# The tokens' transpose, a gate matmul half and a projection half placed elsewhere in a pair's second row

### What does this kernel compute?

```python
x = x + pos_emb[:S][None]
w = x.reshape(B, nW, WIN, H, hd)
attn = softmax(einsum('bnqhd,bnkhd->bnhqk', w, w) * scale)
local = einsum('bnhqk,bnkhd->bnqhd', attn, w).reshape(B, S, D)
comp = conv1d(x.transpose(0, 2, 1), conv_w, stride=4) + conv_b        # 64 tokens of the row
gt = concatenate([comp.transpose(0, 2, 1), global_memory], axis=1)    # 128 tokens, keys and values
ga = softmax(einsum('bshd,bghd->bhsg', xm, gt) * scale)
glob = einsum('bhsg,bghd->bshd', ga, gt).reshape(B, S, D)
mix = sigmoid(concatenate([local, glob], -1) @ gate_w + gate_b)
out = (mix * local + (1 - mix) * glob) @ out_w + out_b
```

### Which lines change?

In the odd rows of every pair that has a pair after it, `turn_g` goes from behind `turn_max(b, 1)` to behind `turn_max(b, 3)`, into another PSUM place; half of the first gate matmuls of the row before (`gate_part`, 4 of 8 recorded matmuls) takes the place that it leaves. ScalarE's `copy_gT` and `first_g` follow, from around unit 1 to around unit 3, and GpSimd's `split_g` goes from ahead of `add_pos` to behind `difference`. In all odd rows the first half of the projection goes ahead of `values(b, 5)`, the rest stays. No work is added or removed.

```diff
--- before.py
+++ after.py
@@ -510,8 +510,6 @@
             ahead, nxt, even = b + 3 < NB, b // R + 1 < NP, b % R == 0
             if b + 3 < NB + R:
                 deviations(b + 3)
-            if nxt and not even:
-                split_g(b // R + 1)
             if ahead:
                 add_pos(b + 3)
             if b == NB - 1:
@@ -522,6 +520,8 @@
                 split_w(b + 2)
             if b > 0:
                 difference(b - 1)
+            if nxt and not even:
+                split_g(b // R + 1)
             if nxt and even:
                 split_w(b + 3)
             if b + 1 < NB:
@@ -572,10 +572,10 @@
                                    start=(k == 0), stop=(k == DT - 1))
             mm.then_inc(m.q_made, 1)
 
-        def turn_g(p):
+        def turn_g(p, bank):
             pe.wait_ge(conv_read, p + 1)
             for k in range(DT):
-                mm = pe.transpose(m.misc[:, k * P:(k + 1) * P], gn[:, k * P:(k + 1) * P], m.ident[:])
+                mm = pe.transpose(bank[:, k * P:(k + 1) * P], gn[:, k * P:(k + 1) * P], m.ident[:])
             mm.then_inc(gT_made, 1)
 
         def scores(b, s):
@@ -706,23 +706,31 @@
                                       m.ident[:])
             mm.then_inc(m.nT_made, 1)
 
-        def gate(b, o):
-
-            if b + o == 0:
+        def gate_part(b, o, parts):
+            if b + o == 0 and parts[0] == 0:
                 pe.wait_ge(rest_in, N_REST)
-            for i, c in enumerate((0, 2, 1, 3)):
+            for i in parts:
+                c = (0, 2, 1, 3)[i]
                 pe.wait_ge(att_read, OPR * b + OPR - (i < 2))
                 mm = pe.matmul(gate_place(b, o), gate_w[:, c, o * P:(o + 1) * P], attT[b % 2][:, c, :],
                                start=(i == 0), stop=(i == 2 * DT - 1))
-            mm.then_inc(gate_made, 1)
+            if parts[-1] == 2 * DT - 1:
+                mm.then_inc(gate_made, 1)
+
+        def gate(b, o):
+            gate_part(b, o, range(2 * DT))
+
+        def project_rows(b, n):
+            pe.wait_ge(mixed, b + 1)
+            for k in range(DT):
+                mm = pe.matmul(proj_place(b)[:, n * D:(n + 1) * D], mixT[:, k, n * P:(n + 1) * P], out_w[:, k, :],
+                               start=(k == 0), stop=(k == DT - 1))
+            if n == NT - 1:
+                mm.then_inc(proj_made, 1)
 
         def project(b):
-            pe.wait_ge(mixed, b + 1)
             for n in range(NT):
-                for k in range(DT):
-                    mm = pe.matmul(proj_place(b)[:, n * D:(n + 1) * D], mixT[:, k, n * P:(n + 1) * P], out_w[:, k, :],
-                                   start=(k == 0), stop=(k == DT - 1))
-            mm.then_inc(proj_made, 1)
+                project_rows(b, n)
 
         def turn_c(c, bank):
             pe.wait_ge(ctx_in[c % 2], 16 * (c // 2 + 1))
@@ -761,7 +769,7 @@
         for k in range(DT):
             compress(0, k)
         turn_c(0, whole_out)
-        turn_g(0)
+        turn_g(0, m.misc)
         keep_warm(7)
         pe.wait_ge(kv_in, 2 * 16)
         keys_values(0, whole_out)
@@ -797,7 +805,7 @@
                 if even:
                     turn_w(b + 2, m.misc)
                 else:
-                    turn_g(p + 1)
+                    gate_part(b - 1, 0, range(DT))
             elif last:
                 pe.wait_ge(proj_read, b - 1)
                 cross_queries(1)
@@ -809,17 +817,20 @@
             if old:
                 if (nxt or last) and even:
                     pe.wait_ge(wT_read, b + 3)
-                elif nxt:
-                    pe.wait_ge(gT_read, p + 2)
                 elif last:
                     pe.wait_ge(m.q_read, 2)
-                gate(b - 1, 0)
+                if nxt and not even:
+                    gate_part(b - 1, 0, range(DT, 2 * DT))
+                else:
+                    gate(b - 1, 0)
             values(b, 1)
 
             scores(b, 4)
             turn_max(b, 3)
             if (nxt or last) and even:
                 turn_w(b + 3, side[1])
+            elif nxt:
+                turn_g(p + 1, side[1])
             if more and even:
                 keys_values(b + 1, side[0])
             values(b, 2)
@@ -830,6 +841,8 @@
                 pe.wait_ge(v_read, b + 2)
             if (nxt or last) and even:
                 pe.wait_ge(wT_read, b + 4)
+            elif nxt:
+                pe.wait_ge(gT_read, p + 2)
             queries_scores(b, 5)
             subtract_max(b, 4)
             if old:
@@ -858,6 +871,9 @@
             subtract_max(b, 6)
             if nxt and even:
                 compress(p + 1, 1)
+            elif not even:
+                pe.wait_ge(tanh_done, DT * b)
+                project_rows(b - 1, 0)
             values(b, 5)
 
             if more:
@@ -868,9 +884,10 @@
                     pe.wait_ge(conv_read, p + 2)
                 elif last and even:
                     pe.wait_ge(m.q_read, 1)
+                if even:
+                    project(b - 1)
                 else:
-                    pe.wait_ge(tanh_done, DT * b)
-                project(b - 1)
+                    project_rows(b - 1, 1)
             values(b, 6)
             keys_scores(b, 7)
         cross_scores(0)
@@ -915,12 +932,12 @@
             act.wait_ge(w_stored, 16 * NP)
             act.copy(wp[:, 0, :, r, :], wT[:, :, r, :]).then_inc(w_first, 1)
 
-        def copy_gT(p):
+        def copy_gT(p, bank):
             act.wait_ge(gT_made, p + 1)
             if p > 0:
                 act.wait_ge(g_split, 3 * p)
             act.copy(gT[:].rearrange("p k (x g) -> p k x g", g=G)[:, :, 0:3:2, :],
-                     m.misc[:, 0:DT * P].rearrange("p (k x g) -> p k x g", k=DT, g=G)).then_inc(gT_read, 1)
+                     bank[:, 0:DT * P].rearrange("p (k x g) -> p k x g", k=DT, g=G)).then_inc(gT_read, 1)
 
         def first_g(p):
             act.wait_ge(gT_read, p + 1)
@@ -1013,7 +1030,7 @@
         act.wait_ge(row0_stored, 16)
         load_first_slots(act, ks[0][:, :, 0, :], first_row, K_PARTS, row0_stacked, range(4))
         copy_cT(0, whole_out)
-        copy_gT(0)
+        copy_gT(0, m.misc)
         first_g(0)
         act.wait_ge(pool_set, 9)
         copy_keys_values(0, whole_out)
@@ -1032,15 +1049,11 @@
             copy_max(b, 1)
             if (nxt or last) and even:
                 copy_wT(b + 2, m.misc[:])
-            elif nxt:
-                copy_gT(b // R + 1)
-            elif last:
+            elif last and not even:
                 copy_cross_queries(1)
             exponentials(b, 1)
             if nxt and even:
                 first_w(b + 2)
-            elif nxt:
-                first_g(b // R + 1)
             elif last and not even:
                 first_q(1)
 
@@ -1051,11 +1064,15 @@
             copy_max(b, 3)
             if (nxt or last) and even:
                 copy_wT(b + 3, side[1])
+            elif nxt:
+                copy_gT(b // R + 1, side[1])
             if more and even:
                 copy_keys_values(b + 1, side[0])
             exponentials(b, 3)
             if nxt and even:
                 first_w(b + 3)
+            elif nxt:
+                first_g(b // R + 1)
 
             exponentials(b, 4)
             if more and even:
```

### What does the profiler show before the change?

The page is one execution under the profiler, slowest core; times in us unless marked ns, Lnnn a source line. Parts: engine busy times, 40 slices in busy tenths (PEclk is TensorE's granted clock), DMA queues, the critical chain, the costliest instruction groups (busy, mean ns, idle before and its releaser), DMA issues.

```text
span 1133.5 us, 28590 instructions
## 1 busy us (share of the span) xinstructions
PE 1067.3 (94%) x11089; PEld 917.9 (81%) x11089; DVE 670.9 (59%) x1318; ACT 648.3 (57%) x873; POOL 554.2 (49%) x678
## 2 busy tenths in 40 slices
PE   7889999999999989999998997999999999999996
PEld 7768777777877766787777776889899999999995
DVE  4587887888888887888786886423324222222221
ACT  2456666566666666777776765444455444444441
POOL 5444455353554233444564665367754444444442
PEclk9999999999999999999998999999999999999998
DMA  8663643637445434665667568575432222333222
GB/s 216 172 177 106 156 132 100 178 101 180 107 108 158 104 100 100 186 172 140 150 129 177 124 161 271 123 157 57 43 54 48 47 48 48 49 51 50 49 43 24
DMA packets 174562, 130.22 MB, mean 115 GB/s; under 512 B 60810, under 2 KB 162927, under 8 KB 174432
## 3 DMA queue, kind: packets, MB, share of 16 engines
q1 hardware_dynamic: 155280, 106.79, 36.6%
q0 software_dynamic: 15840, 18.77, 11.7%
q10 hardware_dynamic: 3312, 2.85, 0.9%
HBM read 88.29 MB, written 40.08 MB: 113 GB/s over the span
## 4 chain that ended last, share of the span: by engine, by line
PE 49%; DMA 5%; issue 2%; DVE 2%; ACT 2%; another core or an unknown queue 1%; SPq 1%; POOL 0%; POOLq 0%; ACTq 0%; DVEq 0%
PE ps_scores L1991 22%; PE ps_out L2026 10%; PE ps_turn L1854 3%; PE ps_misc L1886 2%; DMA weights<-q_scr 2%; PE ps_out L1866 2%; PE ps_scores L1841 2%; DMA q_scr<-qp 2%; PE ps_misc L1807 2%; PE ps_turn L1970 1%; PE ps_misc L1874 1%; PE ps_scores L1834 1%; ACT weights L2199 1%; PE ps_misc L1880 1%
## 5 line engine op out<-in xcount | busy, mean ns | idle before, releaser
L1991 PEld LDWEIGHTS ps_scores<-xgT,weights 128*128 128x128 f32 x2240 | 260.2, 192 | 8.7 <-issue 4.0
L1991 PE MATMUL ps_scores<-xgT,weights 128*128 128x128 f32 x2240 | 262.3, 275 | 4.5 <-issue 3.3
L2508 DVE TENSOR_TENSOR gate<-ps_scores,silu 128x512 f32<-128x512 f32 x70 | 48.4, 692 | 243.3 <-ACT silu L2239 218.0
L960 ACT ACTIVATE weights<-ps_scores 128x1024 f32<-128x1024 f32 x128 | 127.1, 1023 | 77.8 <-PE ps_scores L632 61.4
L2239 ACT ACTIVATE silu<-ps_scores 128x512 f32<-128x512 f32 x70 | 41.8, 597 | 202.4 <-PE ps_scores L1991 177.9
L2026 PE MATMUL ps_out<-w2s,gate 128*128 x552 | 130.6, 379 | 0.0
L2232 ACT COPY weights<-weights 128x2048 f32 x68 | 129.9, 1910 | 0.6 <-issue 0.4
L2026 PEld LDWEIGHTS ps_out<-w2s,gate 128*128 128x128 f32 x552 | 99.5, 190 | 10.7
L1133 DVE TENSOR_REDUCE sa_rowmax<-ps_turn 128x8 bf16<-128x1024 f32 x64 | 77.8, 1216 | 35.9 <-PE ps_turn L609 35.9
L965 ACT CAST weights<-ps_scores 8x1024 bf16<-8x1024 f32 x64 | 64.3, 1004 | 51.7 <-PE ps_scores L623 51.6
L1677 POOL DMA_INDIRECT table<-entry,slot_i x64 | 64.9, 1014 | 46.9 <-PE ps_out L1866 17.2
(11 more groups left out here) (332 smaller groups left out, 2129.4 us busy)
## 6 DMA issues: line engine op xcount, KB each, us to landing
weights<-w_scr SPq DMA_DIRECT2D x60, 256.0 KB, 4.1
weights<-q_scr SPq DMA_DIRECT2D x96, 128.0 KB
ks<-w_scr SPq DMA_DIRECT2D x24, 256.0 KB, 3.9
weights<-k_scr SPq DMA_DIRECT2D x48, 120.0 KB
w_scr<-wp SPq DMA_DIRECT2D x7, 768.0 KB, 3.9
q_scr<-qp SPq DMA_DIRECT2D x14, 384.0 KB
weights<-in_w1T SPq DMA_DIRECT2D x10, 512.0 KB
weights<-in_w3T SPq DMA_DIRECT2D x10, 512.0 KB
```

What stands on the lines that cost most here:

```text
L960: act.activation(probs[s % 2][:], m.scores[s % 2][:], ACT.Exp, scale=SCALE).then_inc(exped, 1)
L1991: mm = pe.matmul(h_ps[r % 2][:, j, c, :], weights[:, j, k, c * P:(c + 1) * P], xgT[r % 2][:, k, :], start=(k == 0), stop=(k == DT - 1))
```

### How long did it take before?

| | |
|---|---|
| median of 3 runs | 1128.65 us (1124.96 to 1129.5) |
| the profiled execution, its own time | 1135.29 us |
| its span | 1133.5 us |
| TensorE matmul busy | 1067.3 us, 94% |
| VectorE busy | 670.9 us, 59% |
| ScalarE busy | 648.3 us, 57% |
| GpSimd busy | 554.2 us, 49% |
| mean granted TensorE clock | 0.991 |

### What was expected?

The prediction took the arrival of the tokens' loads, ahead of TensorE's scores, as the bound: seven pairs times 2.8 us make 19.6, less 2, about 17.5 us, so 1146 us, range 1135 to 1154.

### Did it help?

Slower: a run takes 2.2% more time than it did.

The changed kernel takes 1152.52 us (median of 10 runs, 1146.36 to 1157.65), the kernel before in the same comparison 1125.95 us (1123.31 to 1133.78): ratio 1.0222, 95% interval 1.0192 to 1.0253. It is slower: by 26.6 us going by the medians, by 25.0 us going by the ratio, which is not the quotient of the two medians.

A forecast was written before the change was run, and what follows sets the result against it.

The forecast's parts named there:

- What sets the chain: Row 7: GpSimd's split, behind ScalarE's first part after unit 3's exponential, starts near 219.7 us and ends near 222.2.
- The delay of a pair: Row 7: the tokens' store moves from 219.53 to about 222.3 us, 2.8 us later; seven pairs make 19.6 us.
- a quieter queue: At the tokens' store: 2 us taken off in all, for a store leaving when the stack's loads have drained.
- slack: On the tokens' path from split to scores: none to pay for a later start; four waits already took 2.3 us.
- the prediction's sum: Over the block's seven pairs: 19.6 us of later stores less 2 us, about 17.5 us lost.
- nothing caught up: Behind the wait for the loads: in-order TensorE stands, VectorE's and ScalarE's next scores come behind it, so no delay is recovered.
- The filled gaps: TensorE's small waits in odd rows: pieces win some tenths of a microsecond a row, but nothing back in these rows.
- The prediction's strongest rival: Store and loads take some 3 us less of 11.7; gaps give about 0.5 us per odd row: about 1124 us; no separate chance.

### Why was the prediction right in direction and in the wait, and short in size?

**The main cause.** The loss is the later start of the tokens' path, and nothing else that the change does. That path is a chain with little slack: transpose on TensorE, copy and first bfloat16 part on ScalarE, the split into the other parts on GpSimd, a store to DRAM and six loads, for which TensorE waits ahead of the next pair's first scores against the tokens. With these pieces put back to their early places, and the halved gate and projection kept, the kernel took 1124.5 us against 1126.49 us before; with them late and gate and projection whole it took 1151.63 us, about the changed kernel's 1152.52 us. TensorE's wait for the tokens' loads is 2.3 us before, 24.7 us after, and 5.0 us with the tokens put back. Of the 26.0 us lost some 17 us are the late tokens and some 9 us are TensorE's lower clock behind the new pauses.

**What sets the chain.** The prediction put the start of GpSimd's split behind ScalarE's first part, and that behind the exponential of the row's unit 3. The trace agrees: the exponential at 228.33 us, the first part at 229.25, the split at 229.83 after 1.22 us of idle time, the store at 232.34 as the split ends. The store, which in the kernel before had waited for its turn in the queue behind other loads, now waits for the split. GpSimd's place is one cause by itself: with the transpose, the copy and the first part early and only the split left behind `difference` the kernel took 1135.19 us and TensorE waited 14.0 us; its ratio to the kernel before, 1.005, has an interval of 1.0015 to 1.0085.

**The delay of a pair.** The prediction took it from row 7 alone: the tokens' store 2.8 us later, less about 0.3 us for a quieter queue. Counted from the store of the pair's own operand parts (the stack) to the tokens' store, the six later pairs took 18.3 to 20.9 us before, 19.7 on average, and 23.1 to 24.0 after, 23.2 on average: 3.5 us later. Row 7's store was the latest of the six before (20.9 us), so the pair that was looked at showed the smallest delay, 2.2 us. From the tokens' store to the scores it was 11.3 us on average over seven pairs after, and 12.1 us in the four pairs before that waited at all, so that stretch was about 0.8 us shorter. The two errors nearly cancel, 2.7 us against 2.5. Three of the seven pairs had not waited for their loads before, so there was some slack after all for a part of the delay. With the clock held up the kernel took 1143.2 us: 16.7 us more than before, where seven times 2.7 us would be 18.9 us and the prediction's sum was 17.5 us. That the two are so close is in part luck. What the prediction said of the work behind the wait held: nothing caught up, for from the scores to the next stack store a pair took 16.5 us in the four pairs before that waited, and 16.5 us with the clock held up.

**The filled gaps.** The prediction said that the waits of TensorE which the halves of gate and projection fill give nothing back, since the arrival of the loads sets the end of the row. With the halves the waits for ScalarE in the block are 5.4 us instead of 13.0, and the wait for the loads is 24.7 us instead of 20.2. So 4.5 of the 7.6 us came back as a longer wait; the times, 1152.52 and 1151.63 us, can't be told apart, and a gain of a few microseconds would not show in them.

**The step that was missing: what the pause does to the clock.** The prediction priced a pause at its own length and the slower matmuls behind it at nothing. Behind the pause of 2.87 us ahead of row 8's scores the granted clock stayed at 1.00 for a microsecond, then stood at 0.51 for 3.5 us, the lower of its two levels (1.2 and 2.4 GHz), and came back to 1.00; sixteen value matmuls took 1.08 us there instead of 0.64. Five pairs spent 8.94 us more in the same matmuls. Ten extra matmuls in the wait, which fetched no load earlier, kept the clock at 1.00 and took the time from 1152.52 to 1143.2 us. So about 9.3 of the 26.0 us are the clock, and this term is what separates the rise of 17.5 us as forecast from the 26 us as measured. The forecast time of 1146 us stood nearer to the measured one than that, since it was counted up from 1128.65 us, the median of three runs, where ten runs gave 1125.95. The Trainium skill describes such a loss of the clock in "TensorE: Matmul & The Clock Gate", section "HAM oscillation — how this bites in real kernels": a kernel whose TensorE waits for a transfer in every tile can lose its clock in each of them, and pays for it again and again. The seven pauses here agree, with a granted clock of 0.62 to 0.79 in the 8 us behind each of them.

**The way to the other side.** The prediction's strongest rival was a kernel of about 1124 us, by a store-to-scores path some 3 us shorter in a quieter queue. That path became about 0.8 us shorter.

### What carries over to other kernels?

Before a piece is moved to where an engine has room, follow what it feeds to the next wait: a piece that starts a long chain through other engines and DRAM belongs as early as its data allow, and small, late pieces (here the halves of gate and projection) are the ones to fill gaps with. Look at the slack of every repetition, not of one: the pair that the prediction looked at showed the smallest delay of six, 2.2 us against 3.5 on average. And price a new pause of TensorE with the slower matmuls behind it as well as its length.

### What did the runs show of the hardware that was not expected?

The clock could fall after the wait was over, with TensorE at work again. In the changed kernel the granted clock was 1.00 for the first microsecond behind the pause of 2.87 us and 0.51 only from then on, for 3.5 us; behind the pause of 4.05 us it was 0.50 from the first matmul on, over the next 5.1 us. Pauses of like length cost different amounts: over the 8 us behind the changed kernel's pauses of 4.05 and 3.70 us the clock was 0.66 and 0.62, and over the 8 us behind the other five, 2.87 to 3.75 us, it was 0.79.

A pause did not always cost the clock either. In the kernel with only the split late, pauses of 1.72 and 1.84 us left the granted clock of the following 8 us at 1.00, pauses of 1.92 and 2.83 us brought it to 0.79, and pauses of 2.94 and 2.71 us to 0.64 and 0.60; with the tokens late and gate and projection whole, two pauses of 2.42 and 2.36 us left it at 1.00. What decides between these cases was not tried.
